# A graph kernel in which POOL rests behind each gather, and scatters follow their stage's progress

### What is the reference?

```python
def layer0_attention(x, src, dst):            # 8 heads of 32
    alpha = einsum('ehc,ehc->eh', q[dst], k[src]) / sqrt(32)
    attn = segment_softmax(alpha, dst)
    return segment_sum(v[src] * attn[:, :, None], dst) + x @ Ws + bs

def layer1_router(x, src, dst):               # 4 heads x 4 experts
    h = (x @ W_gat).reshape(M, 4, 4)
    e = leaky_relu(a_src[src] + a_dst[dst], 0.2)
    alpha = segment_softmax(e, dst)
    agg = segment_sum(h[src] * alpha[:, :, None], dst)
    ...                                       # layernorm, top 2 of 4 experts
```

### Which lines change?

Behind each gather of attention and of the scores POOL clears one element per partition of a small buffer and waits for that memset before it goes on. Each scatter waits until its stage has come as far as the scatter's share: the sort by places found, `gate0` by blocks done, the layer-0 experts by matmul groups of the hidden and output layers. The number and data of gathers and scatters stay as they were.

```diff
+        rest = Rest(nc, s, k, "at_")
...
                         in_offset=bass.IndirectOffsetOnAxis(ap=e.src[:, t:t + 1], axis=0)).then_inc(got[t // Q4 % RING], 16)
+                    rest(pool)
...
-                scatter.run(nc, k, pool, pairs, pair, place_i)
+                scatter.run(nc, k, pool, pairs, pair, place_i,
+                            pace=lambda n: [(done, n * NB // (scatter.turns * U))] if n * NB >= scatter.turns * U else [])
...
+            def pace(n):
+                per = scatter.turns * U // NE
+                e, x = n // per, n % per * 16 // per
+                marks = []
+                if 0 < x <= 8 or e and not x:
+                    marks.append((h_done, e * FC + x))
+                elif x > 8:
+                    marks.append((y_done, e * len(TC) + (x - 8) // 2))
+                return [(sem, count) for sem, count in marks if count > 0]
+
...
-                scatter.run(nc, k, pool, pairs, pair, place_i)
+                scatter.run(nc, k, pool, pairs, pair, place_i, pace=pace)
...
+class Rest:
+
+
+    def __init__(self, nc, s, k, name):
+        self.nc, self.k, self.n = nc, k, 0
+        self.rested = s.sem(name + "rested")
+
+    def __call__(self, pool):
+        self.n += 1
+        self.nc.gpsimd.memset(self.k.armed_dummy[:, :], 0.0).then_inc(self.rested, 1)
+        pool.wait_ge(self.rested, self.n)
+
+
...
-    def run(self, nc, k, pool, pairs, pair, place_i, placed=None):
+    def run(self, nc, k, pool, pairs, pair, place_i, placed=None, pace=None):
         for i in range(self.turns):
-            if placed is not None:
-                pool.wait_ge(placed, i + 1)
             if i >= 2:
                 pool.wait_ge(self.sent[i % 2], 16 * U * (i // 2))
             for u in range(U):
                 c = (self.first + i) * U + u
+                if placed is not None:
+                    pool.wait_ge(placed, max(i + 1, 1 + (i * U + u) * (C2 // U - 1) // (self.turns * U)))
+                if pace is not None:
+                    for sem, count in pace(i * U + u):
+                        pool.wait_ge(sem, count)
...
+        rest = Rest(nc, s, k, "gs_")
...
                             in_offset=bass.IndirectOffsetOnAxis(ap=e.src[:, i * U + u:i * U + u + 1], axis=0)).then_inc(got[i % RT], 16)
+                        rest(pool)
```

### What does the profiler show before the change?

How to read it: one execution, slowest core, us unless ns; L and a number is a source line. 1 busy time by engine, 2 the same in 40 slices (tenths; PEclk the granted TensorE clock), 3 DMA queues, 4 the chain that set the end, 5 groups by cost and what they waited for, 6 DMA issues and landing times. The chain is left out here.

```text
span 3404.0 us, 41212 instructions
## 1 busy us (share of the span) xinstructions
PE 2523.8 (74%) x11431; PEld 1605.6 (47%) x11432; DVE 2009.8 (59%) x4056; ACT 1390.4 (41%) x3818; POOL 1708.9 (50%) x1712
## 2 busy tenths in 40 slices
PE   0799677777777756789987777777778578888481
PEld 0355455555555445526652433333336367777371
DVE  2433699999996588200018188888884452222568
ACT  0233364655553133331115388878873022222130
POOL 1243577666661035447725177777770137777100
PEclk9899788888887555589998788888888769999686
DMA  5000566666660000233322133333330211111004
GB/s 114 19 28 28 171 200 201 192 201 192 198 197 29 3 2 2 66 96 97 89 59 70 47 95 96 94 94 96 96 92 2 52 33 34 34 40 34 14 1 161
DMA packets 174630, 286.77 MB, mean 84 GB/s; under 512 B 56528, under 2 KB 117213, under 8 KB 174414
## 3 DMA queue, kind: packets, MB, share of 16 engines
q0 software_dynamic: 79568, 187.15, 20.0%
q1 hardware_dynamic: 79444, 74.85, 7.5%
q10 hardware_dynamic: 15402, 22.14, 1.9%
HBM read 247.75 MB, written 36.25 MB: 83 GB/s over the span
## 5 line engine op out<-in xcount | busy, mean ns | idle before, releaser
L2159 PE MATMUL cv_ps<-cv_msg,cv_hot 128*128 128x512 f32 x880 | 462.5, 686 | 168.0 <-DVE acc L2209 150.4
L2146 POOL DMA_INDIRECT cv_x<-x_tab,e_src x440 | 478.1, 1087 | 200.4 <-issue 88.4
L830 POOL DMA_INDIRECT at_kv<-kv_tab,e_src x440 | 463.4, 1053 | 224.3 <-PE at_a L962 110.3
L2159 PEld LDWEIGHTS cv_ps<-cv_msg,cv_hot 128*128 128x128 f32 x880 | 188.7, 220 | 441.4 <-DVE cv_msg L2198 211.6
L1846 POOL DMA_INDIRECT pairs<-gating_pair,gating_place x288 | 280.4, 974 | 214.0 <-issue 88.3
L2531 POOL DMA_INDIRECT gs_h<-h_tab,e_src x312 | 296.9, 952 | 169.2 <-issue 94.8
L2172 ACT ACTIVATE cv_msg<-cv_x,factors 128x64 f32<-128x64 f32 x1320 | 356.7, 333 | 0.0
L2209 DVE TENSOR_TENSOR acc<-acc,cv_ps 128x256 f32 x880 | 297.2, 411 | 2.4 <-DVE acc L2209 1.8
L2170 ACT ACTIVATE cv_msg<-cv_x,factors 128x256 f32<-128x256 f32 x440 | 217.9, 495 | 162.1 <-DMA cv_x<-x_tab,e_src 162.1
L940 PE MATMUL at_q<-q_parts,at_hot_n 128*128 x1320 | 228.8, 328 | 62.6 <-DVE at_kv L1019 51.0
L962 PE MATMUL at_a<-at_kv,at_hot_e 128*128 128x264 f32 x880 | 250.1, 413 | 4.0 <-DVE at_kv L1035 4.0
(11 more groups left out here) (523 smaller groups left out, 4803.7 us busy)
## 6 DMA issues: line engine op xcount, KB each, us to landing
x_w<-in_L_ffn_w SPq DMA_DIRECT2D x16, 1024.0 KB
at_rel_row<-e_rel_rows SPq DMA_DIRECT2D x110, 128.0 KB, 4.1
experts_out<-gs_y ACTq DMA_DIRECT2D x20, 512.0 KB, 2.7
x_y<-experts_out SPq DMA_DIRECT2D x20, 512.0 KB, 4.9
at_kv<-kv_tab,e_src POOLq DMA_INDIRECT x440, 3.7
cv_x<-x_tab,e_src POOLq DMA_INDIRECT x440, 2.8
kv_tab<-p_qkv SPq DMA_DIRECT2D x25, 256.0 KB, 2.0
gs_h<-h_tab,e_src POOLq DMA_INDIRECT x312, 2.4
```

The costliest lines, as they stand in the source:

```text
L830: nc.gpsimd.indirect_dma_start(out=kv[:, t % (RING * Q4), 0:2 * D], out_offset=None, in_=kv_tab, in_offset=bass.IndirectOffsetOnAxis(ap=e. ...
L2146: nc.gpsimd.indirect_dma_start(out=xg[:, i % RT, u, :], out_offset=None, in_=x_tab, in_offset=bass.IndirectOffsetOnAxis(ap=e.src[:, t:t + ...
L2159: nc.tensor.matmul(ps[u][:, :], hot[:, i % 2, u, :], msg[:, i % 2, u, :], start=True, stop=True).then_inc(summed, 1)
```

### What were the times without the change?

| | |
|---|---|
| median of three runs | 3400.11 us (3395.27 to 3416.21) |
| profiled execution | 3406.09 us, span 3404.0 us |
| busy | PE 2523.8, DVE 2009.8, ACT 1390.4, POOL 1708.9 us |
| attention gathers (L830) | start 364.4 to 1033.5 us |
| scatters (L1846) | start 1236.1 to 1721.0 us |
| scores gathers (L2531) | start 2774.5 to 3165.3 us |

### What did the forecast say?

The prediction took POOL to bound the scores stage and VectorE to be busiest in attention. It summed 3400 + 62 (scores) + 15 (attention) + 4 (scatters) = 3481 us, predicting 3480 us, range 3425 to 3565 us.

### Did it help?

Run time went up by 0.81%.

The change makes the kernel a little slower, by 0.8%: 3430.68 us median of ten runs (3426.93 to 3442.31), against 3402.54 us of before in the same comparison, ratio 1.0081 with a 95% interval of 1.0063 to 1.0100. That is 28 us; 80 us had been forecast.

The account below looks back on a forecast made before the run.

Parts of the forecast that it names:

- The main cause: Scores stage: POOL issues 312 gathers without waiting for a buffer, so whatever is put behind each comes out one for one.
- The price of one memset and its wait: Scores stage: estimated 0.2 us per gather, not taken to fit into the 0.30 us of issue; 62 us over 312 gathers.
- the strongest way to the other side: Scores and attention: memset and wait run inside the 0.30 us of issue, adding nothing; 3404 us; within 1% had chance 0.13.
- Attention: Attention stage: 440 gathers at 0.2 us add 88 us, POOL needs 683 us and catches up with VectorE; about 15 us more.
- The paced scatters: Sort, gate0 and layer-0 experts: pacing removes nothing from the path; last scatters fire near three stages' ends, adding 4 us.

### Why was the prediction right in its direction and wrong in its size?

**The main cause.** In the scores stage POOL alone sets the pace: before the change it issued 312 gathers without once waiting for a buffer, while VectorE waited 283.6 us for their rows. Whatever delays each gather there delays the end, and the change does so by a memset and a wait for it behind each gather. With the memset and its wait put behind the gathers of the scores alone, the kernel took 3430.99 us against 3404.86 us, ratio 1.0086 (1.0054 to 1.0118); the whole change has 1.0081. In the trace the gathers of that stage spread over 28.6 us more than before. With two memsets and two waits behind each gather the kernel took 3498.68 us. This step of the prediction was right.

**The price of one memset and its wait was mis-sized, and this is the step that failed.** The prediction took 0.2 us per gather, from 0.09 to 0.10 us for the smallest memsets and 0.08 us between dependent operations on POOL, put behind an issue gap of 0.30 us that was to stay whole: 62 us. Measured were 0.09 us per gather, 28.8 us. The memset does last 0.113 us, but it starts at once when the gather ends, and the gap behind it is 0.27 us, less than the 0.30 us before. The 0.08 us of a dependent start, counted on top of the gap, did not show up beside it. The prediction called the opposite case, that all of it runs inside the gap, the strongest way to the other side, and gave it as 3404 us; the truth lay between. With the wait moved to behind the next gather, the memset does run inside the gap, and the kernel took 3401.68 us against 3401.70 us, ratio 1.0009 (0.9994 to 1.0024). So it is the wait right behind the memset that costs. That POOL can't prepare the next gather while it waits fits this, but is a reading and was not shown by itself.

The Trainium skill, in "Perfetto Trace Analysis" (Per-instruction lifecycle, GPSIMD Engine Instruction and DMA Instruction — SWDGE (GPSIMD)), has the sequencer decode an instruction, push it into a wait queue and then be ready to decode the next one while the first still waits or runs. The trace agrees in so far as a memset whose wait came one gather later vanished in the gap (0.12 us of 0.30 us). Which part of the gap is decoding no run here shows.

**Attention: the stage did not grow, so this step failed too, by the same price.** The prediction put the same 0.2 us on 440 gathers, reckoned POOL's need as 683 us in a stage of 670 us, and added 15 us. POOL's wait for free buffers fell from 110.3 to 61.0 us and did not vanish; that is 0.11 us per gather, and with it the same reckoning gives 595 us of busy time and issue + 49 us = 644 us, which stays below 670 us. With the memsets of attention alone the kernel took 3405.39 us against 3404.86 us, ratio 1.0010 (0.9996 to 1.0024). POOL did not catch up with VectorE, which was busy for 618 of 676 us.

**The paced scatters: the total was about right, partly by luck.** The prediction added 4 us for the last scatters of three stages, which now wait for their stage's progress and land later. With the pace alone the kernel took 3404.85 us against 3404.86 us, ratio 1.0002 (0.9986 to 1.0018). In its trace the ends of the three stages cost 14.5 us, and two gains that were not forecast give 14.6 us back (the section on what was not expected shows both).

With the measured terms, 29 + 1 + 0 us on 3402.5 us would have been 3432.5 us; the kernel took 3430.7 us.

### What carries over to other kernels?

An engine that never waits for a buffer while its consumer waits for data bounds its stage, and there every added wait counts once per instruction; the same addition was free in a stage where that engine waits for buffers, and can be expected to be so as long as the sum of what is added stays below that wait. An "issue" gap between two gathers is not lost room: here a small memset fitted into it, and the same memset with a wait right behind it started the gap anew. If a dummy operation has to stand between two gathers and nothing needs it done at once, wait for it one gather later.

### What did the runs show of the hardware that was not expected?

**A wait on POOL's own memset costs more than the memset.** With one memset per gather that is waited for a gather later, the 312 of them added 1.9 us to POOL's time in the stage; with the wait right behind it 28.8 us; a second memset with its wait added another 61.6 us, more than twice the first, of which 12 us are 35 gathers that started 0.33 us late.

**With a scatter that leaves at the end of a stage the next stage starts later.** When the sort's scatters keep to its progress, the last one starts only when the sort is all but done, and VectorE's first operation of the next stage comes much later. The wait ahead of that operation, before and with the pace alone:

```profile
DVE n_parts L425 <- PEq L1625: 0.5, 1, 0.5
```

```profile
DVE n_parts L425 <- PEq L1636: 9.4, 1, 9.4
```

This is 8.9 us more, and ScalarE's first wait there grows as much, from 6.2 to 15.2 us. Both kernels with the pace have VectorE's 9.4 us, the five without it 0.5 us. Yet such a scatter lands 2.1 us after its issue by the median; what else fills the time was not tried. Two more stage ends cost 2.9 and 2.7 us: from VectorE's last copy for the first router to the first scatter of rows it is 20.7 us before and 23.6 us with the pace, and from VectorE's last copy of the layer-0 experts to POOL's first gather of their results 4.9 and 7.6 us.

**In the trace it was given back by TensorE's clock and by a load that came in time.** In the stage that routes tokens, TensorE starts its dense work at 1434.1 us before, and at 1440.2 us with the pace alone, both times behind a wait of 11 us for a load. It does so at half clock in both, and full clock comes at 1460 us before, at 1450 us with the pace. The granted clock (0.50 is 1.2 GHz, 1.00 is 2.4 GHz) in windows, before and with the pace alone; behind the window and its length the columns are TensorE's busy time (with its matmuls), its clock, the share of the DMA engines and their GB/s:

```profile
1430.00:1435.00 5.00, 0.87 (x1) 0.50 0.34 99
...
1450.00:1455.00 5.00, 5.00 (x7) 0.50 0.31 108
1455.00:1460.00 5.00, 5.00 (x6) 0.51 0.35 123
1460.00:1465.00 5.00, 5.00 (x12) 1.00 0.36 123
```

```profile
1435.00:1440.00 5.00, 0.00 (x0) 0.50 0.67 181
1440.00:1445.00 5.00, 4.78 (x6) 0.50 0.24 85
1445.00:1450.00 5.00, 5.00 (x7) 0.50 0.38 131
1450.00:1455.00 5.00, 5.00 (x12) 0.95 0.36 123
```

From the stage's first scatter of rows to the first hidden matmul of the experts it is 78.5 us before (1433.7 to 1512.2) and 71.4 us with the pace (1439.7 to 1511.1).

How much of these 7.1 us the pace makes stays open. Full clock came after about 10 us of dense work in both kernels with the pace, but after between about 18 and 33 us in the five without it, and the same stretch took 70.1 and 71.4 us with the pace and 74.7 to 81.4 us without. The two ends of that spread both have unpaced scatters: the kernel whose memset is waited for one gather later (dense work from 1432.4 us), and the one with two memsets (from 1433.3 us), which differ only in the scores stage, 1300 us further on:

```profile
1450.00:1455.00 5.00, 5.00 (x11) 0.92 0.35 120
...
1460.00:1465.00 5.00, 5.00 (x7) 0.50 0.29 101
```

In the experts, TensorE waits for the load of the last expert where the scatters run ahead of it, and its clock falls behind that wait. Before, and below it with the pace alone:

```profile
1710.00:1720.00 10.00, 8.70 (x22) 1.00 1.00 239
1720.00:1730.00 10.00, 8.46 (x26) 0.66 0.05 10
```

```profile
1710.00:1720.00 10.00, 10.00 (x36) 1.00 0.44 126
1720.00:1730.00 10.00, 10.00 (x44) 1.00 0.02 1
```

All five kernels without the pace show this wait of 2.8 to 4.6 us and the fall of the clock at 1710 to 1730 us, and the two with the pace show neither. From the experts' first hidden matmul to VectorE's last copy of their results it is 262.4 us before and 254.9 us with the pace; the five without it lie at 260.9 to 263.7 us, the two with it at 254.9 and 255.4 us. Together: 8.9 + 2.9 + 2.7 - 7.1 - 7.5 = -0.1 us between these two traces, where the medians differ by 0.01 us with an interval of about -5 to 6 us. That it comes out so near to nothing is luck of these terms, since the 7.1 us alone varied by several us among kernels without the pace. Why the pace makes that load come in time, whether by fewer scatters beside it or by another moment, was argued from these rows alone and not tried by itself.
